# A cross-attention and ternary FFN kernel: the first two slots written out per engine in an order of their own

## The edit

Slots 0 and 1 are no longer calls of `slot` with `first=True`: each engine has their pieces written out one by one, in an order of their own, up to the start of slot 2, and the common slot loses its `first` cases. In the new order:

- SyncE asks for the second batch's context before the first tile is transposed, for W3's first two quarters and then xT(1) before tile 1 is transposed, and for W3's third quarter and x(1) behind that.
- VectorE takes its quarter of W3's magnitudes ahead of gate(1, 0), and W2's clips and tile 1's factors come earlier.
- ScalarE scales W2's quarter 1, which was GpSimd's, and scales W1's quarter 3 behind the first silu.
- GpSimd quantizes tile 0 and computes the first series ahead of scaling W1's quarter 2, and the third coefficient ahead of scaling W3's quarter 2. The series for arctanh has two terms less, and its final choice takes two instructions instead of four.
- `stage_a_mean` has one more wait, in every slot.

```diff
             def four(b, **kw):
                 for j in range(TPB):
                     slot(b, j, **kw)
-            four(0, first=True, attn=True, prep=True)
+            for j in range(2, TPB):
+                slot(0, j, attn=True, prep=True)
             with eng.Fori(1, B - 2) as b:
                 four(b, attn=True, prep=True)
             four(B - 2, attn=True)
...
             for k in range(WC):
                 load_w(stageB[:, :], w2T, k, w_in[1][k])
 
+            load_ctxc(1)
             transpose_12(0, 0)
-            load_ctxc(1)
-            load_xT(1)
             sp.dma_start(g3b[:, :], g3.partition_broadcast(P)).then_inc(s_gain3_in, 16)
             sp.wait_ge(s_w1_act, 1)
             load_w(stageA, w3T, 0, w_in[2][0])
+            load_ctxr(1)
             sp.wait_ge(s_w1_act, 2)
             load_w(stageA, w3T, 1, w_in[2][1])
+            load_xT(1)
+            transpose_12(1, 1)
+            sp.wait_ge(s_w1_pool, 1)
+            load_w(stageA, w3T, 2, w_in[2][2])
             load_x(1)
-            load_ctxr(1)
-
-            def slot(b, j, first=False, last=False, attn=False, prep=False):
+            sp.wait_ge(s_w1_act, 3)
+            load_w(stageA, w3T, 3, w_in[2][3])
+            load_x(2)
+            load_ctxc(2)
+            transpose_12(2, 0)
+            for h in range(NHALF):
+                transpose_3(0, h)
+            load_xT(2)
+            sp.wait_ge(s_w3_act, 2)
+            sp.wait_ge(s_w3_dve, 1)
+            sp.wait_ge(s_w3_pool, 1)
+
+            def slot(b, j, last=False, attn=False, prep=False):
...
                 pool.wait_ge(s_x1_made, t + 1)
                 if later(t):
                     pool.wait_ge(s_a_ga, 2 * t)
+                    pool.wait_ge(s_a_vs, t)
                 pool.nop(nofuse=True)
                 nc.gpsimd.tensor_scalar(anm[:, :], x1sum[:, j:j + 1], -1.0 / D, 0.0, ALU.mult, ALU.add).then_inc(s_a_nm, 1)
 
...
                 pool.wait_ge(s_hp_made, NCH * t + n + 1)
                 if later(t, 2):
                     pool.wait_ge(s_c3_made, NHALF * (t - 2) + n * NHALF // NCH + 1)
-                elif n == 0 and t == 1:
-                    pool.wait_ge(s_w2_act, 1)
+                elif n == 0:
+                    pool.wait_ge(s_w2_act, t + 1)
                 part = slice(n * CH, (n + 1) * CH)
                 nc.gpsimd.tensor_tensor(gh[q][:, part], hp[:, part], g3b[:, part], ALU.mult).then_inc(s_gh_made, 1)
 
...
                 sv, r, sq = ws[:, cols], ser[:, cols], sqr[:, cols]
                 pool.wait_ge(s_w_mean, i + 1)
                 step(nc.gpsimd.tensor_tensor(sq, sv, sv, ALU.mult))
-                step(nc.gpsimd.tensor_scalar(r, sq, 1.0 / 17, 1.0 / 15, ALU.mult, ALU.add))
-                for k in range(13, 0, -2):
+                step(nc.gpsimd.tensor_scalar(r, sq, 1.0 / 13, 1.0 / 11, ALU.mult, ALU.add))
+                for k in range(9, 0, -2):
                     step(nc.gpsimd.tensor_scalar(r, r, sq, 1.0 / k, ALU.mult, ALU.add))
-                step(nc.gpsimd.tensor_scalar(low[:, cols], sv, 0.25, 1.0, ALU.is_lt, ALU.mult))
+                step(nc.gpsimd.tensor_scalar(low[:, cols], sv, 0.25, 1.0 / (QMAX * QUANTUM), ALU.is_lt, ALU.mult))
                 step(nc.gpsimd.tensor_scalar(r, r, sv, low[:, cols], ALU.mult, ALU.mult))
-                step(nc.gpsimd.tensor_scalar(high[:, cols], low[:, cols], -0.5, 0.5, ALU.mult, ALU.add))
+                step(nc.gpsimd.tensor_scalar(high[:, cols], low[:, cols], -0.5, 0.5 / (QMAX * QUANTUM), ALU.mult, ALU.add))
 
             def arctanh_choice(i, n):
                 cols = slice(i, i + 1)
                 r = ser[:, cols]
                 pool.wait_ge(s_coef_ln, n)
                 step(nc.gpsimd.tensor_tensor(lns[:, 0, cols], lns[:, 0, cols], lns[:, 1, cols], ALU.subtract))
-                step(nc.gpsimd.tensor_tensor(high[:, cols], high[:, cols], lns[:, 0, cols], ALU.mult))
-                step(nc.gpsimd.tensor_tensor(r, r, high[:, cols], ALU.add))
-                nc.gpsimd.tensor_scalar(wc[:, cols], r, 1.0 / (QMAX * QUANTUM), 0.0, ALU.mult, ALU.add).then_inc(s_coef_ready, 1)
+                nc.gpsimd.tensor_scalar(wc[:, cols], lns[:, 0, cols], high[:, cols], r, ALU.mult, ALU.add).then_inc(s_coef_ready, 1)
                 pool.wait_ge(s_coef_ready, i + 1)
 
             def weight_scale(i, src, dst, k, done):
...
             attention(0)
             stage_a_mean(0, 0)
             stage_a_root(0)
+            stage_a_mean(1, 1)
+            quantize_12(0)
+            arctanh_series(0)
             weight_scale(0, stageA, W1f, 2, s_w1_pool)
-            quantize_12(0)
-            stage_a_mean(1, 1)
-            arctanh_series(0)
             stage_a_root(1)
-            weight_scale(1, stageB[:, :], W2f, 1, s_w2_pool)
             arctanh_choice(0, 1)
             stage_a_worth_gate(0)
             weight_scale(1, stageB[:, :], W2f, 3, s_w2_pool)
-
-            def slot(b, j, first=False, last=False, attn=False, prep=False):
+            stage_a_mean(2, 2)
+            quantize_12(1)
+            arctanh_series(1)
+            stage_a_mean(3, 3)
+            stage_a_worth_gate(1)
+            pool.wait_ge(s_gain3_in, 16)
+            gain_3(0, 0, 0)
+            stage_a_root(2)
+            gain_3(0, 1, 0)
+            gain_3(0, 2, 0)
+            quantize_12(2)
+            gain_3(0, 3, 0)
+            arctanh_choice(1, 1)
+            stage_a_worth_value(0)
+            stage_a_root(3)
+            attention(1)
+            stage_a_worth_value(1)
+            gain_3(1, 0, 1)
+            gain_3(1, 1, 1)
+            stage_a_worth(2, 2)
+            stage_h_root(0, 0)
+            arctanh_series(2)
+            arctanh_choice(2, 2)
+            weight_scale(2, stageA, W3f, 2, s_w3_pool)
+            gain_3(1, 2, 1)
+
+            def slot(b, j, last=False, attn=False, prep=False):
...
                 if later(t):
                     act.wait_ge(s_q3_in[h], 16 * t)
                 elif h == 0:
-                    act.wait_ge(s_w2_pool, 2)
+                    act.wait_ge(s_w2_pool, 1)
                 act.wait_ge(s_h_f, t + 1)
                 part = slice(h * HALF, (h + 1) * HALF)
                 nc.scalar.activation(c3[:, part], gh[q][:, part], ACT.Copy, scale=hf[:, :]).then_inc(s_c3_made, 1)
...
             weight_abs(0, stageA, 2, s_w1_abs)
             stage_a_var(0)
             weight_abs(0, stageA, 3, s_w1_abs, WN // 2)
-            for k in (0, 1, 3):
-                weight_scale(0, stageA, W1f, k, s_w1_act)
-            stage_a_var(1)
+            weight_scale(0, stageA, W1f, 0, s_w1_act)
+            weight_scale(0, stageA, W1f, 1, s_w1_act)
             weight_abs(1, stageB[:, :], 2, s_w2_abs)
             weight_abs(1, stageB[:, :], 3, s_w2_abs, WN // 2)
+            stage_a_var(1)
             table(1, ACT.Ln)
             logs(0, 2, 1)
+            weight_scale(1, stageB[:, :], W2f, 1, s_w2_act)
             table(2, ACT.Silu)
             weight_scale(1, stageB[:, :], W2f, 2, s_w2_act)
-
-            def slot(b, j, first=False, last=False, attn=False, prep=False):
+            silu(0, 0, 0)
+            weight_scale(0, stageA, W1f, 3, s_w1_act)
+            silu(0, 1, 0)
+            stage_a_var(2)
+            weight_abs(2, stageA, 0, s_w3_abs)
+            silu(0, 2, 0)
+            weight_abs(2, stageA, 1, s_w3_abs)
+            attention_ccT(1)
+            silu(0, 3, 0)
+            square(0, 0)
+            silu(1, 0, 1)
+            stage_a_var(3)
+            weight_abs(2, stageA, 3, s_w3_abs)
+            silu(1, 1, 1)
+            attention_half(1)
+            square(0, 1)
+            silu(1, 2, 1)
+            weight_scale(2, stageA, W3f, 0, s_w3_act)
+            silu(1, 3, 1)
+            attention_exp(1)
+            weight_scale(2, stageA, W3f, 3, s_w3_act)
+            attention_probT(1)
+            quantize_3(0, 0, 0)
+            logs(2, 3, 2)
+            square(1, 0)
+            quantize_3(0, 1, 0)
+            table(3, ACT.Silu)
+
+            def slot(b, j, last=False, attn=False, prep=False):
...
                     for h in range(NHALF):
                         quantize_3(t - 1, h, (j - 1) % 2)
                 silu(t, 1, j % NZ)
-                if first and j == 0:
-                    attention_ccT(1)
-                    weight_abs(2, stageA, 0, s_w3_abs)
-                if first and j == 1:
-                    attention_exp(1)
                 if attn and j == 1:
                     attention_probT(b + 1)
-                if first and j == 1:
-                    logs(2, 3, 2)
-                    table(3, ACT.Silu)
-                    weight_scale(2, stageA, W3f, 0, s_w3_act)
                 if prep and j == 2:
                     two(x_sum, b + 2, 2)
-                if attn and j == 0 and not first:
+                if attn and j == 0:
                     attention_half(b + 1)
                     two(x_square, b + 1, 2)
-                busy = attn and j in (0, 2) or first and j == 1
```

(172 more changed lines are left out.)

20 lines of the change are left out of this document (4 added, 16 removed).

## The program it belongs to

```python
# x (8, 512, 512), ctx (8, 64, 512), w1, w2 (2048, 512), w3 (512, 2048)
def act_quant(x):
    scale = 127.0 / clip(max(abs(x), -1), 1e-4)
    return clip(round(x * scale), -128, 127) / scale
def ternary(w):
    s = mean(abs(w))
    return round(tanh(w / (s + 1e-8))) * arctanh(s)
def linear_bit(x, w, g):
    return act_quant(rmsnorm(x, g)) @ ternary(w).T
x = x + xattn(layernorm(x), ctx, mask)      # softmax over 64 context rows
y = layernorm(x)
h = silu(linear_bit(y, w1, g1)) * linear_bit(y, w2, g2)
out = x + linear_bit(h, w3, g3)
```

## The kernel as it stood

| | |
|---|---|
| time, median of 3 runs | 456.91 us (455.36 to 456.97) |
| the profiled execution | 456.24 us, span 454.4 us |
| TensorE busy | 396.6 us (87%) |
| VectorE busy | 400.7 us (88%) |
| ScalarE busy | 342.7 us (75%) |
| GpSimd busy | 342.7 us (75%) |
| steady slots, 160 to 400 us: TensorE, VectorE | 234.6, 229.3 of 240 us |
| W3's quarters, issue to landing | 9.3 us, 1 MB each |

### Its profile

How to read it: one execution, slowest core, us unless ns; L and a number is a source line. 1 busy time by engine, 2 the same in 40 slices (tenths; PEclk the granted TensorE clock), 3 DMA queues, 4 the chain that set the end, 5 groups by cost and what they waited for, 6 DMA issues and landing times.

```text
span 454.4 us, 8236 instructions
## 1 busy us (share of the span) xinstructions
PE 396.6 (87%) x1854; PEld 176.2 (39%) x1854; DVE 400.7 (88%) x927; ACT 342.7 (75%) x615; POOL 342.7 (75%) x539
## 2 busy tenths in 40 slices
PE   7226553799999999999999999999999999999994
PEld 6002221244444444344434444444344444444442
DVE  3799776789999999999999999999999999999863
ACT  1586545987898879986998699878988796777752
POOL 0168758788878888788878887888778887888860
PEclk9655695999999999999999999999999999999999
DMA  6999821444668436734674467644684425454531
GB/s 265 396 375 412 292 103 23 126 107 100 92 180 198 92 95 173 191 86 115 184 170 96 115 117 206 151 99 109 167 191 92 101 63 114 90 109 95 128 70 46
DMA packets 110503, 67.44 MB, mean 148 GB/s; under 512 B 100752, under 2 KB 100880, under 8 KB 106768
## 3 DMA queue, kind: packets, MB, share of 16 engines
q1 hardware_dynamic: 110480, 67.19, 56.6%
HBM read 34.14 MB, written 8.39 MB: 94 GB/s over the span
## 4 chain that ended last, share of the span: by engine, by line
PE 54%; DVE 16%; ACT 10%; issue 10%; DMA 3%; POOL 3%; SPq 1%; DVEq 1%; POOLq 0%; ACTq 0%
PE S L1180 33%; PE DN L1209 16%; DVE stageB L920 4%; DVE hm L926 4%; DMA X<-in_w1T 3%; PE R L1159 3%; ACT stageB L695 2%; ACT L650 2%; ACT prob L650 2%; ACT sg L703 2%; DVE X L960 1%; POOL W2q L574 1%; ACT junk_x L673 1%; PE R L1134 1%; ACT W1q L724 1%
## 5 line engine op out<-in xcount | busy, mean ns | idle before, releaser
L525 POOL TENSOR_TENSOR stageB<-stageB,g3b 128x512 f32<-128x512 f32 x128 | 163.8, 1287 | 34.1 <-DVE stageB L920 28.8
L1180 PE MATMUL S<-W2q,q12T 128*128 128x512 f16 x512 | 134.8, 387 | 3.0 <-DVE W2q L995 2.6
L1180 PE MATMUL S<-W1q,q12T 128*128 128x512 f16 x512 | 135.1, 388 | 0.3 <-ACT sg L703 0.2
L1209 PE MATMUL DN<-W3q,stageB 128*128 128x512 f16 x512 | 125.7, 379 | 3.9 <-DMA stageB<-stageB 3.1
L703 ACT ACTIVATE sg<-S,asc 128x512 f32<-128x512 f32 x128 | 86.8, 681 | 24.3 <-PE S L1180 19.8
L920 DVE TENSOR_TENSOR stageB<-sg,S 128x512 f32<-128x512 f32 x128 | 85.7, 676 | 16.9 <-ACT sg L703 10.5
L926 DVE TENSOR_REDUCE hm<-stageB 128x1 f32<-128x512 f32 x128 | 86.2, 675 | 0.2 <-POOL stageB L525 0.2
L695 ACT ACTIVATE stageB<-stageB,hf 128x1024 f16<-128x1024 f32 x64 | 69.9, 1141 | 8.9 <-DVE hf L946 8.9
L1180 PEld LDWEIGHTS S<-W2q,q12T 128*128 128x128 f16 x512 | 50.0, 99 | 68.0 <-DVE W2q L995 4.0
L1180 PEld LDWEIGHTS S<-W1q,q12T 128*128 128x128 f16 x512 | 48.9, 99 | 67.7 <-ACT sg L703 10.3
L1209 PEld LDWEIGHTS DN<-W3q,stageB 128*128 128x128 f16 x512 | 49.0, 98 | 64.9 <-DMA stageB<-stageB 4.1
(11 more groups left out here) (115 smaller groups left out, 424.2 us busy)
## 6 DMA issues: line engine op xcount, KB each, us to landing
xTs<-in_xT SPq DMA_DIRECT2D x8, 1024.0 KB, 6.9
X<-in_x SPq DMA_DIRECT2D x8, 1024.0 KB, 6.2
out_x<-X SPq DMA_DIRECT2D x32, 256.0 KB, 2.7
X<-in_w1T SPq DMA_DIRECT2D x4, 1024.0 KB, 12.5
stageB<-in_w2T SPq DMA_DIRECT2D x4, 1024.0 KB, 20.5
X<-in_w3T SPq DMA_DIRECT2D x4, 1024.0 KB, 9.3
ctxr<-in_ctx SPq DMA_DIRECT2D x16, 128.0 KB, 3.0
ctxc<-in_ctx SPq DMA_DIRECT2D x8, 128.0 KB, 4.0
```

The lines of the kernel that those rows point to most:

```text
L525: nc.gpsimd.tensor_tensor(gh[q][:, part], hp[:, part], g3b[:, part], ALU.mult).then_inc(s_gh_made, 1)
L1180: mm = nc.tensor.matmul(bank[n % 2][:, :], q12T[q][:, i * KD + k, :], w[:, n, k, :], start=(k == 0), stop=(k == KD - 1))
L1209: mm = nc.tensor.matmul(DN[:, :], q3T[:, k, :], W3q[:, k, :], start=(k == 0), stop=(k == KH - 1))
```

## Measured

Run time went down by 1.6%.

| | before | after |
|---|---|---|
| median | 456.9 us | 448.77 us (448.05 to 449.92) |
| ratio | | 0.9835, 95% interval 0.9814 to 0.9857 |
| span of the profiled execution | 454.4 us | 446.9 us |

The account below looks back on a forecast made before the run. The prediction took the first two slots as bound by order, not work, with 12.2 us of VectorE idle time to win. Counting 7 us won gave 456.9 - 7 = 449.9 us; it predicted 450.0 us, range 445.5 to 455.0.

Parts of the forecast that it names:

- only the start of the steady slots counts: Steady slots, TensorE busy 234.62 of 240 us: what happens before them moves the end only by their starting time.
- VectorE's idle time is the budget: First two slots, 50 to 90 us: almost no VectorE work is removed, so only its 12.2 us idle can be won.
- 7 of 12.2 us won: VectorE's idle time, 50 to 90 us: 7 us counted as won, 5 left in hand-overs among the four engines.
- its 84: First work of slot 2, gate(2, 0): expected near 84 us instead of 90.96 us, the end moving with it.
- W3's mean held the two slots: First two slots: TensorE's W3 sum waits 13.24 us for VectorE's quarter; the mean was expected some 12 us sooner.
- the shorter arithmetic was mostly off the path: GpSimd's shorter series: two steps saved per weight, 2 us over three weights, mostly off the path.
- The price of 0.34 us a step: GpSimd's series steps: each taken as 2.41/7 = 0.34 us, two saved per weight.
- the fixed order would make VectorE wait for W3's last clips: GpSimd's third coefficient ahead of scaling W3: slot 2 3 us later, 460 us; slower by over 0.5% had chance 0.05.

## Looking back

### Why the prediction was right in size and wrong in what it put first

**The main cause.** In the first two slots VectorE waited for its partners (4.8 us for TensorE's up products, 3.5 us for GpSimd's quantizing, 3.3 us for ScalarE), and the first two were late because their queues held an attention piece ahead of the piece that VectorE needed. VectorE's idle time between 36 us and the first gate of slot 2 fell from 13.24 to 3.58 us, its busy time rose by 1.36 us, and that gate came 8.30 us sooner (82.66 instead of 90.96 us); the rest of the span stayed 363 to 364 us long. Reordering TensorE, ScalarE and GpSimd around an untouched VectorE, with the shorter arithmetic, brought 1.0% of the measured 1.65%: 451.25 us against 456.31 us. Part of the wait for the up products is TensorE's lower clock behind its 4.98 us of idling (four products in 1.89 us, where they took 1.04 us at full clock); the runs do not separate it from the order.

**That only the start of the steady slots counts: right.** From the first gate of slot 2 to the end took 363.44 us before and 364.24 us after. In the six other kernels it was 363.3 to 366.4 us, so a difference of 1 or 2 us can also arise behind that gate.

**That VectorE's idle time is the budget, with 7 of 12.2 us won: right, a little low.** The idle time is 13.24 us when counted up to that gate, and 9.66 us were won. The forecast had no term for the other sign, 1.36 us of longer VectorE instructions. The net of 8.3 us stands against the forecast's 7, the gate at 82.66 us against its 84, and 448.77 us against 450.0. The 7 us were a count of the whole idle time and not a price of each wait, so that a low gain and a missing loss cancelled in part is luck.

**That W3's mean held the two slots, TensorE having idled 13.24 us for VectorE's quarter of the magnitudes: wrong.** The mean did come 12.9 us sooner, as the forecast had it (12), but it isn't what paid. This was the step named first. With the quarter and the mean moved forward alone, W3's sum was read 7.9 us sooner, the first gate of slot 2 came 0.3 us later, and the kernel took 457.92 us against 455.88 us. TensorE's 13.24 us of idling became 3.20 us, followed by 9.90 us at the next piece of its queue, which needs the attention's exponentials, and these hang on the statistics for which GpSimd was waiting. In the kernel before only 2.61 + 0.68 us of VectorE's waits hung on W3's sum. With the pieces put back behind the second gate of tile 1 in the new order the mean came 1.9 us later, the first gate of slot 2 came 1.3 us later, and the kernel took 451.7 us. By its ratio that is between nothing and 5 us given back. What the mean's early place is worth in the new order beyond these 1.9 us stays open.

**What stood in its place.** The prediction passed over the waits for the up products of tile 0 (4.8 us) and for GpSimd's quantizing of tile 2 (3.5 us), and so over the two orders that made them. With TensorE's attention pieces alone put back ahead of those products the kernel took 452.8 us, and VectorE had one new wait of 5.1 us in the profiled execution, the longest of that kernel; W3's sum was 5.8 us late there as well. With GpSimd's attention piece alone put back ahead of the quantizing it took 454.95 us: GpSimd idled 5.09 us for VectorE's statistics, VectorE then 5.8 us for GpSimd, and W3's mean stood where the change had put it (63.64 against 63.71 us). Either misplacement thus costs half of the gain or more.

**That the shorter arithmetic was mostly off the path: wrong.** Put back alone, it moved the first gate of slot 2 by 2.76 us (the time went to 453.46 us, part of which is a lower clock in the last products). In the new order VectorE's one long wait is for GpSimd, 2.6 us for the root of tile 2, so its short steps are on the path. The price of 0.34 us a step was off too: the third coefficient's seven steps took 2.41 us in the kernel before, its five in the changed one 2.86 us, and seven in the new order 4.52 us. Undone singly, TensorE's order, GpSimd's order and the arithmetic cost 3.7, 6.1 and 4.0 us by their ratios, together more than the 7.5 us of the whole: undoing one also takes away part of what the others bring.

**That the fixed order would make VectorE wait for W3's last clips: did not come.** GpSimd finished scaling W3's quarter at 78.83 us, and the clip that needs it ran at 79.89 us, behind other work of VectorE. The four clips of W3 did get longer, 1.07 us on average against 0.69, which is part of the 1.36 us above.

**Left open.** ScalarE's taking over W2's second quarter, the new order of the loads, and GpSimd's earlier quantizing of tile 0 and earlier coefficients were not tried alone. The last 3 us, between the kernel with only the partners' few pieces moved and the changed one, belong to these and to VectorE's own order together.

### What to carry to other kernels

Price an order by the idle gaps of the engine that has the most work in that stage, and ask of each gap what stands ahead of the awaited piece in the partner's queue. The longest wait in a trace isn't always the costliest: here a wait of 13 us on TensorE was worth nothing when shortened alone, as the next piece in its queue waited in its place, and gaps of 1.9 to 3.5 us on VectorE were worth 5. Once VectorE was nearly full, GpSimd, which had been slack, was the next limit, and its smallest instructions began to count.

### What the runs showed of the hardware

A clip of a quarter on VectorE took 0.67 us when it ran unhindered, and 2.27 us when one of GpSimd's large instructions had begun before it. In the changed kernel, first VectorE's timeline:

```profile
...
41.89 2.27 DVE L1011 TENSOR_SCALAR W1q<-W1q 128x2048 f16<-128x2048 int16 x1
44.08 0.67 DVE L1011 TENSOR_SCALAR W2q<-W2q 128x2048 f16<-128x2048 int16 x1
...
```

and GpSimd's:

```profile
...
34.51 0.34 POOL L559 TENSOR_SCALAR ser<-ser,ws,low 128x1 f32<-128x1 f32 x1
...
41.63 1.98 POOL L575 TENSOR_SCALAR W2q<-stageB,winv 128x2048 int16<-128x2048 f32 x1
...
44.17 2.76 POOL L517 TENSOR_SCALAR c<-ga,af 128x512 f16<-128x512 f32 x2
...
50.98 1.30 POOL L559 TENSOR_SCALAR ser<-ser,ws,low 128x1 f32<-128x1 f32 x1
...
58.27 1.37 POOL L517 TENSOR_SCALAR c<-ga,af 128x512 f16<-128x512 f32 x2
...
```

GpSimd's scaling began at 41.63 us and ended at 43.61 us; the clip, begun at 41.89 us, ended at 44.16 us, 0.55 us behind it: nearly all of it ran after the scaling, not beside it. The Trainium skill, SBUF — State Buffer, "Who interferes with whom", has an instruction of VectorE in a two-port mode and one of GpSimd contend for a shared pair of ports: the one that issues first holds it for the whole instruction, and the other is blocked. The pair of rows agrees, with 2.27 against 0.67 us for the same clip. It goes the other way too: the clip at 44.08 us began just ahead of GpSimd's two quantizing steps at 44.17 us and took 0.67 us, and those two, with more clips of VectorE beside them, took 2.76 us instead of 1.37 us at 58.27 us.

One coefficient step of GpSimd took 1.30 us at 50.98 us and 0.34 us at 34.51 us, so one-column steps are stretched as well; what held this one is not shown. Of VectorE's 1.36 us of longer busy time the largest items are W2's scaling (2.34 us, 1.29 us in the kernel before) and the clips of W3 (1.07 us each on average, 0.69 us before); other instructions got shorter.
